# Four graphs' distances as one burst of matmuls, their exponentials in a row, three adjacencies turned together

**Trace summary.** How to read it: one execution, slowest core, us unless ns; L and a number is a source line. 1 busy time by engine, 2 the same in 40 slices (tenths; PEclk the granted TensorE clock), 3 DMA queues, 4 the chain that set the end, 5 groups by cost and what they waited for, 6 DMA issues and landing times.

```text
span 373.9 us, 6331 instructions
## 1 busy us (share of the span) xinstructions
PE 337.8 (90%) x2077; PEld 293.8 (79%) x2077; DVE 244.2 (65%) x552; ACT 156.1 (42%) x289; POOL 114.2 (31%) x92
## 2 busy tenths in 40 slices
PE   0479899989999899989999899989999899999992
PEld 0366899769987799769987799768987799779981
DVE  2679967588338857488348856588347857485254
ACT  1246625552445405552445505552335505562141
POOL 2137151510542041610643041610643041602400
PEclk9995699999999999999999999999999999999997
DMA  6723110120202021120203011120002110001001
GB/s 197 224 64 79 36 56 3 56 58 29 86 1 86 30 67 48 46 68 28 84 0 84 28 58 54 33 80 29 28 0 84 28 56 0 1 0 51 7 0 56
DMA packets 29031, 18.90 MB, mean 51 GB/s; under 512 B 3155, under 2 KB 28886, under 8 KB 28886
## 3 DMA queue, kind: packets, MB, share of 16 engines
q1 hardware_dynamic: 27718, 18.62, 17.1%
q10 hardware_dynamic: 1296, 0.07, 0.3%
HBM read 14.49 MB, written 4.19 MB: 50 GB/s over the span
## 4 chain that ended last, share of the span: by engine, by line
PE 75%; DVE 9%; issue 7%; ACT 4%; DMA 2%; ACTq 1%; DVEq 1%
PE conv_bank L1001 42%; PE gate_bank L1001 9%; PE front_bank L1125 8%; PE front_bank L1088 4%; PE front_bank L1001 3%; PE front_bank L1114 3%; DMA bn<-in_L_gnn_bn_m 2%; DVE stats L751 2%; PE front_bank L1106 2%; PE gate_bank L1163 2%; PE front_bank L1071 2%; ACT edge L530 1%; DVE scratch L878 1%; PE front_bank L1096 1%; DVE edge L847 1%
## 5 line engine op out<-in xcount | busy, mean ns | idle before, releaser
L1001 PE MATMUL conv_bank<-leaf_hi,filt_hi 128*128 128x256 f32 x320 | 96.1, 300 | 1.2 <-ACT leaf_hi L559 1.2
L1001 PE MATMUL conv_bank<-leaf_lo,filt_hi 128*128 128x256 f32 x320 | 92.3, 288 | 0.0
L1001 PE MATMUL conv_bank<-leaf_hi,filt_lo 128*128 128x256 f32 x320 | 92.1, 288 | 0.0
L1001 PEld LDWEIGHTS conv_bank<-leaf_hi,filt_hi 128*128 128x128 f32 x320 | 61.7, 193 | 2.0 <-ACT leaf_hi L559 1.6
L1001 PEld LDWEIGHTS conv_bank<-leaf_lo,filt_hi 128*128 128x128 f32 x320 | 61.7, 193 | 0.2
L441 POOL TENSOR_TENSOR scratch<-hT,scratch 128x512 f32<-128x512 f32 x16 | 24.4, 1553 | 122.3 <-DVE scratch L790 122.3
L1001 PEld LDWEIGHTS conv_bank<-leaf_hi,filt_lo 128*128 128x128 f32 x320 | 61.4, 192 | 0.0
L860 DVE SCALAR_TENSOR_TENSOR xc_lo<-scratch,xc_hi 128x512 fp32r<-128x512 f32 x16 | 18.6, 1167 | 39.6 <-ACT xc_hi L550 32.8
L1125 PE MATMUL front_bank<-edge,msg 128*128 128x256 f32 x128 | 30.3, 382 | 9.6 <-issue 9.6
L781 DVE SCALAR_TENSOR_TENSOR hT_lo<-front_bank,hT_hi 128x512 fp32r<-128x512 f32 x16 | 11.0, 691 | 37.7 <-ACT hT_hi L595 37.7
L1125 PEld LDWEIGHTS front_bank<-edge,msg 128*128 128x128 f32 x128 | 23.7, 189 | 15.1 <-issue 11.8
(11 more groups left out here) (154 smaller groups left out, 779.1 us busy)
## 6 DMA issues: line engine op xcount, KB each, us to landing
adj_sb<-in_adj SPq DMA_DIRECT2D x32, 256.0 KB, 2.7
x_ring<-in_x SPq DMA_DIRECT2D x8, 512.0 KB, 3.9
out<-x_ring SPq DMA_DIRECT2D x16, 256.0 KB, 2.3
scratch<-in_L_gnn_conv_w SPq DMA_DIRECT2D x1, 1088.0 KB, 6.9
edge<-in_L_gnn_w_ih SPq DMA_DIRECT2D x1, 384.0 KB, 8.7
edge<-in_L_gnn_w_hh SPq DMA_DIRECT2D x1, 192.0 KB, 6.4
edge<-in_L_gnn_conv_w ACTq DMA_DIRECT2D x1, 64.0 KB, 3.1
edge<-in_L_gnn_w_msg SPq DMA_DIRECT2D x1, 64.0 KB
```

What stands on the lines that cost most here:

```text
L1001: last = pe.matmul(out_ap, lhs, rhs, start=start and n == 0, stop=stop and n == len(terms) - 1)
```

**Old kernel.**

| | before |
|---|---|
| time, median of 3 runs | 375.6 us (375.18 to 376.82) |
| the profiled execution | 375.69 us, span 373.9 us |
| TensorE (PE) busy | 337.8 us, 90% of the span, granted clock 0.97 on average |
| VectorE (DVE) busy | 244.2 us, 65% |
| ScalarE (ACT) busy | 156.1 us, 42% |
| GpSimd (POOL) busy | 114.2 us, 31% |
| chain that ended last | PE 75%, DVE 9%, issue 7%, ACT 4% |
| the group from 170.10 to 211.00 us | 40.90 us: PE 39.09, DVE 27.23, ACT 18.15, POOL 13.44 us busy, clock 1.00 |

**Reference program.**

```python
xc = jnp.transpose(x, (0, 2, 1))
h = jax.nn.relu(_bn(_conv1d(xc, conv1_w, 0), ...))           # 1x1 convolution
h = _bn(_conv1d(h, conv2_w, 8), ...)                         # 17 taps along the nodes
x_conv = jnp.transpose(jax.nn.relu(h + xc), (0, 2, 1))
s = x @ w_se.T + b_se                                        # 3 coordinates of a node
sq = jnp.sum(s * s, axis=-1)
dist = sq[:, :, None] + sq[:, None, :] - 2.0 * jnp.einsum('bnd,bmd->bnm', s, s)
A = jnp.exp(-dist) * mask                                    # mask = adj
msg = jax.nn.relu(x @ w_msg.T + b_msg)
x_nmp = jnp.einsum('bnm,bmd->bnd', A, msg)
x_in = jnp.concatenate([x_conv, x_nmp], axis=-1)
gi, gh = x_in @ w_ih.T + b_ih, x @ w_hh.T + b_hh             # r, z, n parts
r, z = jax.nn.sigmoid(gi_r + gh_r), jax.nn.sigmoid(gi_z + gh_z)
nn_ = jnp.tanh(gi_n + r * gh_n)
return (1.0 - z) * nn_ + z * x
```

**Modification.**

- The uses of the front's banks get a table of their own (`BANK`, and `BEFORE` for the use that must be read first) in place of the rotation by three. All four distances stand ahead of the adjacencies.
- Distances of the four graphs are one run of eight matmuls on TensorE, first the four graphs' first halves, then the second halves, each graph in its strip of rows and in a bank of its own: the three front banks, and for graph 3 a convolution bank (`cb[2]`; `cb[1]` in the first group).
- ScalarE takes the four exponentials one behind the other, ahead of the gates' tanh and the leaves. The conversion of the second half of the convolution's output and the first gate state come ahead of the distance rows.
- TensorE turns adjacencies 0 to 2 in a row behind the end of the first gates, and adjacency 3 behind the gate R1.
- VectorE takes the next group's row statistics first, then edge products 0 to 2, and product 3 behind the first leaf remainder, ahead of the blend.

The core of the diff:

```diff
+BANK = {T0: 0, T1: 1, M0: 2, M1: 0, M2: 1, C0: 2, C1: 0, SR: 1, D0: 2, D1: 0, D2: 1, J0: 2, J1: 0, J2: 1,
+        J3: 2, N0: 0, N1: 1}
+BEFORE = {M1: T0, M2: T1, C0: M0, C1: M1, SR: M2, D0: C0, D1: C1, D2: SR, J0: D0, J1: D1, J2: D2, J3: J0,
+          N0: J1, N1: J2, T0: N0, T1: N1, M0: J3}
+        def distance_bank(b, first):
+            if b < 3:
+                return fbk[BANK[D[b]]]
+            return cb[1] if first else cb[2]
...
 # ScalarE, step
-                        if back and h == 0:
-                            relu_conv(gb, 0)
+                        if back:
+                            relu_conv(gb, h)
+                    if second:
+                        act.wait_ge(bias_set, 4)
+                    if back:
+                        gate_state(gb, 0)
...
                     act.activation(rows[:], fbk[BANK[SR]][:], ACT.Copy).then_inc(rows_ready, 1)
-                    edges(g, 0)
+                    for b in range(GB):
+                        edges(g, b, first)
...
-                if back:
-                    relu_conv(gb, 1)
-                    if second:
-                        act.wait_ge(bias_set, 4)
-                    gate_state(gb, 0)
-                if front:
-                    edges(g, 1)
                 if back:
                     gate_sigmoid(gb, 0, 0)
                     gate_sigmoid(gb, 0, 1)
...
                 if front:
-                    edges(g, 2)
                     leaves_hi(g, A)
                 if back:
                     gate_sigmoid(gb, 1, 0)
                 if front:
                     leaves_hi(g, C)
-                    edges(g, 3)
 # VectorE, step
+                if front and load:
+                    x_arrived(it + par, 1 - par)
                 if back:
                     outputs(gb, 1)
                     relu_conv_lo(gb, 0)
                     relu_conv_lo(gb, 1)
                 if front and load:
-                    x_arrived(it + par, 1 - par)
+                    norm_stats(it + par, 1 - par, g + 1)
                 if front:
                     edge_weights(g, 0)
-                if front and load:
-                    norm_stats(it + par, 1 - par, g + 1)
-                if front:
                     edge_weights(g, 1)
+                    edge_weights(g, 2)
                 if back:
                     new_gate(gb, 0)
                 if front:
                     leaves_lo(g, 0)
-                    edge_weights(g, 2)
+                    edge_weights(g, 3)
                 if back:
                     blend(hT[1 - par], gb, 0)
                 if front:
                     leaves_lo(g, 1)
                     leaves_lo(g, 2)
-                    edge_weights(g, 3)
                 if back:
                     new_gate(gb, 1)
 # TensorE
-            def graph_edges(g, b):
-                bank = front_bank(D[b], g)
+            def distances(g, first):
+                banks = [front_bank(D[b], g) for b in range(3)] + [distance_bank(3, first)]
                 pe.wait_ge(rows_ready, g + 1)
-                mine = slice(SLOT * b, SLOT * b + KDIST)
                 for mt in range(2):
-                    last = pe.matmul(bank[:, mt * nodes:(mt + 1) * nodes],
-                                     rows[mine, mt * P:(mt + 1) * P], rows[mine, 2 * P:4 * P],
-                                     start=True, stop=True)
-                last.then_inc(front_done, 1)
+                    for b in range(GB):
+                        mine = slice(SLOT * b, SLOT * b + KDIST)
+                        last = pe.matmul(banks[b][:, mt * nodes:(mt + 1) * nodes],
+                                         rows[mine, mt * P:(mt + 1) * P], rows[mine, 2 * P:4 * P],
+                                         start=True, stop=True)
+                        if mt == 1:
+                            last.then_inc(front_done, 1)
+            def turn_adjacency(g, b):
                 bank = front_bank(J[b], g)
                 pe.wait_ge(adj_in[b], 16 * (g + 1))
...
 # TensorE, step
-                if front:
-                    graph_edges(g, 0)
+                if back:
+                    pe.wait_ge(y_ready, 2 * gb + 2)
+                if front:
+                    distances(g, first)
                 if back:
                     xc_is_ready(gb, 0)
                     gate_end(R0, 1, 0)
                     gate_end(Z0, 2, 0)
                     gate_end(IN0, 0, 0)
                 if front:
-                    graph_edges(g, 1)
-                if back:
-                    pe.wait_ge(y_ready, 2 * gb + 2)
+                    turn_adjacency(g, 0)
+                    turn_adjacency(g, 1)
+                    turn_adjacency(g, 2)
+                    pe.wait_ge(exp_ready, GB * g + GB)
+                if back:
                     gate_state(1 - par, gb, 1)
...
                     gate_end(R1, 1, 1)
                 if front:
-                    graph_edges(g, 2)
+                    turn_adjacency(g, 3)
                 if back:
                     pe.wait_ge(rz_ready, 4 * gb + 1)
                     gate_start(1 - par, Z1, 2, 1)
                     gate_end(Z1, 2, 1)
-                if front:
-                    graph_edges(g, 3)
-                if back:
                     pe.wait_ge(rz_ready, 4 * gb + 2)
                     gate_start(1 - par, IN1, 0, 1)
                     gate_end(IN1, 0, 1)
```

More of the change, by code:

```diff
@@ L40 @@
 KDIST = 4 * ROWS
-(T0, T1, M0, M1, M2, C0, C1, SR, D0, J0, D1, J1, D2, J2, D3, J3, N0, N1) = range(18)
+(T0, T1, M0, M1, M2, C0, C1, SR, D0, D1, D2, D3, J0, J1, J2, J3, N0, N1) = range(18)
 J = (J0, J1, J2, J3)
@@ L287, in half_of_x @@
             return x_ring[:, bass.ds(at, half_tiles * P)].rearrange("p (t c) -> p t c", c=P)
+        def distance_bank(b, first):
+            if b < 3:
+                return fbk[BANK[D[b]]]
+            return cb[1] if first else cb[2]
         def ms_bank(n, nt):
-            return fbk[(M0 + n) % 3][:, 0:nt * MS].rearrange("p (t c) -> p t c", c=MS)
+            return fbk[BANK[M0 + n]][:, 0:nt * MS].rearrange("p (t c) -> p t c", c=MS)
         samples = sect[:].rearrange("p s b n -> p (s b) n")
@@ L525, in new_state, with edges @@
                 act.activation(gate[:, h, 0], gate[:, h, 0], ACT.Tanh, bias=ih_bias[:, 2:3]).then_inc(n_ready, 1)
-            def edges(g, b):
+            def edges(g, b, first=False):
                 act.wait_ge(front_done, FRONT * g + D[b] + 1)
-                act.activation(edge[:, b].rearrange("p t n -> p (t n)"), fbk[D[b] % 3][:],
+                act.activation(edge[:, b].rearrange("p t n -> p (t n)"), distance_bank(b, first)[:],
                                ACT.Exp).then_inc(exp_ready, 1)
@@ L565, in gathered_hi @@
                     act.wait_ge(front_done, FRONT * g + N0 + h + 1)
-                    act.activation(nm_hi[:, h * 512:(h + 1) * 512], fbk[(N0 + h) % 3][:],
+                    act.activation(nm_hi[:, h * 512:(h + 1) * 512], fbk[BANK[N0 + h]][:],
                                    ACT.Copy).then_inc(nm_hi_ready, 1)
@@ L593, in step @@
                         act.wait_ge(front_done, FRONT * g + T0 + h + 1)
-                        act.activation(hT[par][:, cols], fbk[(T0 + h) % 3][:], ACT.Relu).then_inc(hT_ready, 1)
-                        act.activation(hT_hi[par][:, cols], fbk[(T0 + h) % 3][:],
+                        act.activation(hT[par][:, cols], fbk[BANK[T0 + h]][:], ACT.Relu).then_inc(hT_ready, 1)
+                        act.activation(hT_hi[par][:, cols], fbk[BANK[T0 + h]][:],
                                        ACT.Relu).then_inc(hT_hi_ready, 1)
@@ L618, in step @@
                         act.wait_ge(front_done, FRONT * g + C0 + h + 1)
-                        v = fbk[(C0 + h) % 3][:].rearrange("p (b n m) -> p b n m", b=2, m=2)
+                        v = fbk[BANK[C0 + h]][:].rearrange("p (b n m) -> p b n m", b=2, m=2)
                         pad = HALO // 2
@@ L628, in step @@
                     act.wait_ge(front_done, FRONT * g + SR + 1)
-                    act.activation(rows[:], fbk[SR % 3][:], ACT.Copy).then_inc(rows_ready, 1)
-                    edges(g, 0)
+                    act.activation(rows[:], fbk[BANK[SR]][:], ACT.Copy).then_inc(rows_ready, 1)
+                    for b in range(GB):
+                        edges(g, b, first)
                     if first:
-                        edges(0, 1)
                         filters_hi(B)
-                        edges(0, 2)
                         leaves_hi(0, B)
-                        edges(0, 3)
                         leaves_hi(0, A)
@@ L642, in step @@
                         return
-                elif back:
+                else:
                     relu_conv(gb, 0)
-                if back:
                     relu_conv(gb, 1)
-                    if second:
-                        act.wait_ge(bias_set, 4)
                     gate_state(gb, 0)
-                if front:
-                    edges(g, 1)
                 if back:
```

(12 more changed lines are left out.)

**Predicted.** The prediction took TensorE to bound the steady groups, with one real gap per group: 375.6 us less 9.6 us for the gaps before the gather and 8.5 us for the distances gives 357.5 us, range 352.5 to 365.5.

**After the run.** The edit saved 5.5% of the run time.

| | before | after |
|---|---|---|
| time, median | 375.5 us (375.18 to 376.82) | 354.79 us (353.83 to 356.16) |
| ratio | | 0.9445, 95% interval 0.9406 to 0.9484 |
| the profiled execution | 375.69 us, span 373.9 us | 353.83 us, span 351.8 us |
| PE busy | 337.8 us, 90% | 320.8 us, 91% |
| DVE busy | 244.2 us, 65% | 256.6 us, 73% |

What follows compares the result with a forecast made beforehand.

Steps and rivals of the forecast that it cites:

- The wait before the gather: TensorE's idle before the gather's second half, 1.6 us in each of six groups, goes when VectorE's fourth edge product moves earlier: 9.6 us.
- the first term: The 9.6 us saving from ending six 1.6 us gaps before the gather, by moving the fourth edge product and starting VectorE's queue earlier.
- The burst: On TensorE, eight distance matmuls together in four strips of rows save about 1.2 us in each of seven groups, some 8.5 us.
- four pairs to one burst: On TensorE, four distance pairs, 1.7 us a group, become one run of eight matmuls that may overlap, taking 0.5 to 1.0 us.
- fewer switches beside it: On TensorE, fewer turns to other weights and operands come with the gathered distances; no separate size was given.
- a pair's turn to other weights and operands costs more than its columns: In one graph's two distance matmuls on TensorE, 0.43 us together, switching was said to cost more than the columns.
- The next limit: The first convolution after the gather, whose bank the new-state sum frees; that sum moves forward too, at most a small new wait.
- The way to the other side: Product 0 waits behind 2.4 us of statistics, the fourth adjacency for its bank: half a microsecond in seven groups, no gain, 379 us.

**Why the prediction was right, and which step of it was wrong.**

The change made the kernel 20.7 us faster, 375.5 to 354.79 us, and 357.5 us had been forecast. Two parts make it up, as forecast: the end of a wait, worth some 12 us, and the burst of distances, worth 9.2 us. But the first has another cause than the one given.

**The wait before the gather (forecast 9.6 us).** TensorE stood idle 1.6 us in each of six groups before the second half of the gather, because VectorE's fourth edge product came late. That was read rightly. The step that failed is the one that said what cures it: moving that product ahead of the leaf remainders, and letting the row statistics fill VectorE's idle stretch. Neither does it alone. With only the product moved the kernel took 374.19 us, and 7.9 us of wait stood on the next bank, which the new-state sum frees. With only the statistics moved it took 376.57 us, no different from before. The two together were not run without the rest. But with the statistics moved, edge products 1 to 3 and the new-state sum stand where they stood before, within 0.02 us of the same distance from the gather (in most groups product 1 starts 5.85 us ahead of it in both kernels), so nothing shows that the pair would do more than the product alone.

The main cause is on ScalarE, in the kernel before:

```profile
195.35 0.60 ACT L530 ACTIVATE edge<-front_bank 128x512 f32<-128x512 f32 x1 [1.93 <-PE front_bank L1106]
195.85 0.62 ACT L550 ACTIVATE xc_hi<-scratch 128x512 fp32r<-128x512 f32 x1
...
196.57 1.88 DVE L860 SCALAR_TENSOR_TENSOR xc_lo<-scratch,xc_hi 128x512 fp32r<-128x512 f32 x1 [4.61 <-ACT xc_hi L550]
```

ScalarE's conversion of the convolution output's second half (L550) stood behind the first exponential (L530), which waits for the distances. VectorE, which takes its work in the order written, sat 4.61 us for it at the remainder of that half (L860), and everything behind was late. With ScalarE's conversion and first gate state alone put ahead of the distance rows, and nothing else changed, VectorE's wait is 0.55 us, no gap is left before the gather or behind it, and the kernel took 363.76 us, ratio 0.9668 (0.9635 to 0.9702). The gate state was not tried apart from the conversion; in the kernel before no engine waited for it. That one move is worth 12 us, more than half of the whole change. It is more than the 9.6 us of listed idle: from one first gather matmul to the next group's turn the time fell by 1.84 us, 16.41 to 14.57 us, while the profile lists 1.6 us of gap, and the fourth adjacency lost its wait for an exponential, 0.19 us a group.

That the first term came near is partly luck: the change held the cure, but in a move that the prediction doesn't name.

**The burst (forecast 8.5 us).** With ScalarE's conversion and the statistics moved but the distances still spread, the kernel took 364.01 us; the change as a whole took 354.79 us. The burst, with its exponentials and three adjacencies in a row and the new place of product 3, is thus worth 9.2 us (neither the exponentials nor product 3 were tried apart from the burst). On TensorE the stretch from the first distance matmul to the first gather matmul fell from 12.35 to 10.70 us, 1.65 us a group, where 1.2 us had been forecast.

With all distances taken from one strip of rows, which leaves out the distances of graphs 1 to 3, that stretch took 11.39 us, and this splits the gain. The overlap of four strips is worth 11.39 - 10.70 = 0.69 us a group, the eight matmuls 0.43 us in place of 1.13 us. Standing in one place is worth 12.35 - 11.39 = 0.96 us. Some 0.6 us of that is in the distance matmuls: four separate pairs of 0.43 us are 1.7 us, one run of eight is 1.13 us. Another 0.3 us is three slow starts (0.33 us from the last gate product to the first distance, against 0.23 us between gate products), and the little that remains came with the adjacencies in a row. So the term that had a price, four pairs to one burst, gave about the forecast 1.2 us (1.7 to 0.43 us); the "fewer switches beside it", which had none, gave the other 0.4 us. One reading in it was wrong, that a pair's turn to other weights and operands costs more than its columns: in the run from one strip the matmuls start 0.12 us apart, so the columns are some 0.24 us of a pair's 0.43 us and the turn the smaller part.

On the overlap the Trainium skill, "TensorEngine Tiling (Array Packing)", section "Theoretical Speedup", gives up to 4 times for a contraction of at most 32 rows. By this case's traces it was 1.13 / 0.43 = 2.6 times for eight matmuls of 20 rows, with 0.2 us in both from the last of them to the next gate product.

**The next limit (forecast: at most a small new wait).** Right: the new-state sum did move forward with VectorE's queue, from 4.2 us behind the gather's first matmul to 2.9 us in the groups shown. (It stood 1.5 us behind the fourth product in the rows that the prediction read, not 1.4 us.) The small wait has a number too. From the first gather matmul to the next group's turn TensorE takes 14.57 us where nothing waits, with ScalarE's conversion alone moved, and 14.96 us in the kernel after. So 0.39 us a group, some 2.3 us in six groups, is given back to VectorE's new-state sum. That is also most of why taking the overlap away cost 2.05 us and not eight times 0.69 us: a TensorE that comes later doesn't meet this wait. In one such group VectorE has no idle time from the statistics (144.69 us) to that sum (159.35 us), and 2.6 us of the stretch are two small operations slowed beside GpSimd, as told below. They are the likely source of the 0.39 us, but no run took them out.

**The way to the other side (forecast 379 us, by product 0 behind the statistics and the fourth adjacency's wait for its bank).** It didn't come: in the six groups of the kernel after no adjacency waits, and product 0, which does run behind the statistics, can cost no more than the 0.39 us above. With the statistics put back behind product 0 in the changed kernel, the time rose by 13.0 us to 367.76 us. With product 0 first, products 1 to 3 run behind the statistics, and the new-state sum comes some 1.7 us later a group: the first convolution matmul starts 5.5 us behind the gather's first, in place of 3.75 us. Some 10 us of the 13.0 us are this; the other 3 us are two groups in which TensorE's clock fell.

**What to carry to other kernels.**

A gap on the busiest engine is traced back past the instruction that ends it: the product that came late was late because its engine had stood 4.61 us for another engine's conversion, and that conversion, moved with the gate state behind it, gave 12 of 20.7 us. Reordering two instructions of a late queue only moves the wait to the other one: with the late product moved alone, 1.4 us came of 9.6 us. Small matmuls of another shape (20 rows among 128) were worth gathering in one place even before they overlapped: 0.96 us of the 1.65 us a group came from that, with the adjacency transposes gathered beside them. A move can be worth nothing in one kernel and much in the next: without the burst the early statistics gave nothing (364.01 us with them and 363.76 us without, both with ScalarE's conversion moved), and with the burst putting them back cost 13.0 us.

**What the runs showed of the hardware.**

VectorE's statistics, moved up, ran beside GpSimd's leaf differences and were slowed. VectorE and then GpSimd in the kernel after, then VectorE in the kernel before:

```profile
146.35 1.43 DVE L763 TENSOR_TENSOR spread<-stats 128x8 f32<-128x8 f32 x1
147.69 0.17 DVE L764 TENSOR_TENSOR mean<-stats 128x8 f32<-128x8 f32 x1
147.78 1.51 DVE L765 TENSOR_TENSOR veps<-stats 128x8 f32<-128x8 f32 x1
```

```profile
146.19 1.55 POOL L476 TENSOR_TENSOR diff<-sect 128x816 f32<-128x816 f32 x1 [0.22 <-POOL sect L469]
147.70 1.56 POOL L478 TENSOR_TENSOR diff<-sect 128x804 f32<-128x804 f32 x1
```

```profile
200.63 0.17 DVE L756 TENSOR_TENSOR spread<-stats 128x8 f32<-128x8 f32 x1
200.72 0.17 DVE L757 TENSOR_TENSOR mean<-stats 128x8 f32<-128x8 f32 x1
200.81 0.17 DVE L758 TENSOR_TENSOR veps<-stats 128x8 f32<-128x8 f32 x1
```

Two operations on 8 elements a partition took 1.43 and 1.51 us, each ending when GpSimd's operation did; with no GpSimd operation beside them, in the kernel before, the same took 0.17 us. The eight operations that gather the statistics, with one input each, took 1.63 us in both kernels, beside GpSimd in the kernel after and without it before. The wait is 2.6 us of VectorE's time a group and counts as busy in the profile (244.2 to 256.6 us). The Trainium skill, "SBUF — State Buffer", section "Who interferes with whom", says that a VectorE instruction with two SBUF inputs contends with a GpSimd instruction that reads SBUF, and that the pair of ports which the two share is an exclusive lock. This trace agrees, with 1.43 us in place of 0.17 us.

TensorE's clock fell in the kernel with the statistics put back: after idle waits of 1.75 and 1.96 us the granted clock of the next 12.7 us was 0.87, a mean over the levels 1.2 and 2.4 GHz, and the same work took 1.5 us more than at 1.00. After waits of 1.76 to 2.22 us in the other four groups it stayed at 1.00, so the length of the wait alone doesn't tell the two apart.
